# Attention output products by token tiles with gated weights, and x added by VectorE

### What is the reference?

```python
mod = (silu(c) @ wmod).reshape(B, 6, 1, -1)
sa, ca, ga, sb, cb, gb = (mod[:, i] for i in range(6))
ga = (2 * (ga >= 0) - 1) * maximum(abs(ga), 0.25)      # gb likewise
h = layernorm(x) * (1 + ca) + sa
q, k, v = shape(h @ Wq), shape(h @ Wk), shape(h @ Wv)
w = softmax(q @ k.T + rel_emb[bucket])                 # per head
x = x + ga * (concat_heads(w @ v) @ Wo)
h = layernorm(x) * (1 + cb) + sb
top1 = argmax(h @ gate_w.T)
routed = sum(relu((h * onehot[e]) @ w1[e] + b1[e]) @ w2[e] + b2[e] for e in range(2))
x = x + gb * (routed + relu(h @ sw1 + sb1) @ sw2 + sb2)
```

### Which lines change?

The products of all pairs are made token-major, four tiles of 128 columns each, into one bank (`WOUT`); the last pair's second half goes to a bank of its own. GpSimd multiplies each pair's part of Wo by the gate, spread over the partitions by a product before pair 2's scores. VectorE adds the banks to x in SBUF, and the second normalisation reads x there. In the FFN, the second half's turn, modulation and routing come one or two steps later. The gate is computed in fewer steps and before pair 1.

```diff
 def row_tile(ph, t):
-    return (x if ph == 0 else RESID_BANKS[2 * t // TPB])[:, t * P:t * P + P]
+    return x[:, t * P:t * P + P]
...
+def gate_output_weights(n):                       # GpSimd
+    o = n * PAIR_COLS + WO
+    pool.wait_ge(gate_row_done, 1)
+    pool.wait_ge(*pair_loaded(n, WO))
+    pool.tensor_tensor(w_raw[:, o:o + P], w_raw[:, o:o + P], gate_row[:, :], ALU.mult).then_inc(wo_gated, 1)
...
 lower_parts(it, 0)
+for n in {0: (), 1: (0, 1), LAST - 1: (LAST - 1, LAST)}.get(it, (it,)):
+    gate_output_weights(n)
...
 last_lower_part(1, 1, 0)
+inverse_std(1, 0)
 last_lower_part(1, 1, 1)
-inverse_std(1, 0)
...
+act.wait_ge(gates_ready, 1)                       # ScalarE, before pair 1
+act.activation(gate_diag[:, 0:P], ident, ACT.Copy, scale=gates[:, 0:1]).then_inc(diag_done, 1)
 for it in range(1, LAST):
...
+    if it == 1:
+        act.wait_ge(spread_gate, 1)
+        act.activation(gate_row[:, :], TURN[:, 0:P], ACT.Copy).then_inc(gate_row_done, 1)
...
-act.wait_ge(wo_done, PAIRS - 2)
-for half in HALVES:
-    act.activation(attn_T[:, half], WOUT[:, half], ACT.Copy, scale=gates[:, 0:1]).then_inc(attn_out, 1)
...
-if j == 4:
-    keep_residual(0)                              # ScalarE, x from its bank
-if j == 8:
+if j == 9:
     modulate_hi(1, 1, 3, 4)
-if j == 10:
-    keep_residual(1)
...
+def add_to_x(attention, cols):                    # VectorE
+    dve.tensor_tensor(x[:, cols], attention[:, cols], x[:, cols], ALU.add).then_inc(x_summed, 1)
...
 def last_row_stats(half):
     dve.wait_ge(resid, half + 1)
+    if half == 0:
+        add_to_x(WOUT, LEFT)
+        dve.wait_ge(x_summed, 1)
+    else:
+        dve.wait_ge(x_summed, 2)
+        add_to_x(RIGHT_BANK, RIGHT)
+        dve.wait_ge(x_summed, 3)
     tile_stats(1, 2 * half)
...
 scaled_context(LAST - 1, 0)
-gate_out_weights()
...
 last_lower_part(1, 1)
+add_to_x(WOUT, RIGHT)
 normalise_rows(1, (0, 1))
...
-if j == 8:
+if j == 9:
     modulated_rows(1, 1, 3, 4)
-if j == 9:
+if j == 10:
     modulated_lo(1, 1, 2)
-if j == 11:
+if j == 13:
     mask(1, 0, 0)
     mask(1, 0, 1)
...
-def out_product(n):                               # TensorE
-    pe.matmul(WOUT[:, :], w_raw[:, o:o + P], ctxT[:, :], start=n == 0, stop=n == LAST - 2).then_inc(wo_done, 1)
+def token_product(n, tiles=range(TPB)):
+    source, o = (ctxT if n < LAST else last_ctxT), n * PAIR_COLS + WO
+    pe.wait_ge(wo_gated, n + 1)
+    if n < LAST:
+        pe.wait_ge(ctx_out, n + 1)
+    for t in tiles:
+        cols, right = slice(t * P, t * P + P), n == LAST and t >= TPB // 2
+        mm = pe.matmul((RIGHT_BANK if right else WOUT)[:, cols], source[:, cols], w_raw[:, o:o + P],
+                       start=n == 0 and t == 0 or right and t == TPB // 2, stop=n == LAST and t == tiles[-1])
+    return mm
...
 last_scores(0, 0, 0)
-out_product(LAST - 2)
 last_scores(0, 0, 1)
+token_product(LAST - 2)
...
 attend(LAST - 1, 1, BACK)
-keep_x(0)
 last_scores(0, 1, 0)
 last_scores(0, 1, 1)
-keep_x(1)
-add_attention(0)
 turn_context(LAST - 1)
 last_scores(0, 1, 2)
 last_scores(0, 1, 3)
-add_attention(1)
-pe.wait_ge(ctx_out, LAST)
-token_product(LAST - 1, 0)
 last_scores(1, 0, 1)
 last_scores(1, 0, 2)
+token_product(LAST - 1)
 attend_last(0)
 last_scores(1, 0, 3)
 last_scores(1, 0, 0)
-token_product(LAST - 1, 1)
 turn_last_context(0)
...
+if j == CHUNKS:                                   # TensorE, in up(j)
+    pe.wait_ge(ln[1]["lo"], 2)
...
-if j == 8:
+if j == 9:
     turn_rows(1, 1)
-if j == 11:
-    pe.wait_ge(masked, 4)
+if j == 13:
+    pe.wait_ge(x_summed, 2)
     pe.wait_ge(ln[1]["hi"], 2)
     pe.wait_ge(ln[1]["lo"], 2)
     gate_passes(1, ("hi", "lo"))
```

More of the change, by code:

```diff
@@ L192, in adaln_program @@
         ctxT = sb("ctxT", [P, S])
-        attn_T = sb("attn_T", [P, S])
         last_ctxT = sb("last_ctxT", [P, S])
@@ L215, in adaln_program @@
         gate_diag = sb("gate_diag", [P, 3 * P])
+        gate_row = sb("gate_row", [P, P])
         out_rows = sb("out_rows", [P, 2 * P])
-        wo_gated = sb("wo_gated", [P, 2 * P])
         gates = sb("gates", [P, 6])
@@ L268, in adaln_program @@
                   "norm_done", "ctxT_done", "ctx_out", "wo_done"))
+        gate_step_done = sem("gate_step_done")
         y_scaled = sem("y_scaled")
-        diag_done, spread_gate, wo_ready = sem("diag_done"), sem("spread_gate"), sem("wo_ready")
-        attn_out, resid, x_kept = sem("attn_out"), sem("resid"), sem("x_kept")
+        diag_done, spread_gate, gate_row_done, wo_gated = map(
+            sem, ("diag_done", "spread_gate", "gate_row_done", "wo_gated"))
+        resid, x_summed = sem("resid"), sem("x_summed")
         gate_done, masked, up_done, hid_done, hid_lo_done, down_done, y_done = map(
@@ L298, in adaln_program @@
         LAST_PV = (PROJ, PV)
-        RESID_BANKS = (bank[3], bank[2])
-        GATE_BANK, MOE_BANKS = WOUT, (PV, TURN)
+        GATE_BANKS, MOE_BANKS = (bank[3], WOUT), (PV, TURN)
+        RIGHT_BANK = bank[2]
         UP_BANKS = (bank[0], bank[1], PROJ)
@@ L644, in residual_with_bias @@
             def residual_with_bias(half):
-                pool.wait_ge(x_kept, half + 1)
+                pool.wait_ge(ln[1]["xn"], 2 * half + 2)
                 pool.wait_ge(rows_copied, 1)
@@ L798, in _ @@
                     act.wait_ge(ffn_ready, 1)
-                    for i, scale in enumerate((gates[:, 0:1], gates[:, 1:2], b2g[:, 0:1])):
+                    for i, scale in enumerate((gates[:, 1:2], b2g[:, 0:1]), 1):
                         act.activation(gate_diag[:, i * P:i * P + P], ident, ACT.Copy, scale=scale).then_inc(diag_done, 1)
@@ L836, in last_context_out @@
                 act.activation(last_ctxT[:, HALVES[half]], TURN[:, HALVES[half]], ACT.Copy).then_inc(last_ctx_out, 1)
-            def keep_residual(half):
-                act.wait_ge(ln[1]["xn"], 2 * half + 2)
-                act.activation(x[:, HALVES[half]], RESID_BANKS[half][:, HALVES[half]], ACT.Copy).then_inc(x_kept, 1)
             act.wait_ge(pv_done, 2 * LAST - 1)
             last_exponentials(0, 0, HALF_ORDER[0])
-            act.wait_ge(wo_ready, 1)
-            act.activation(out_rows[:, :], TURN[:, P:3 * P], ACT.Copy).then_inc(rows_copied, 1)
-            act.wait_ge(wo_done, PAIRS - 2)
-            for half in HALVES:
-                act.activation(attn_T[:, half], WOUT[:, half], ACT.Copy, scale=gates[:, 0:1]).then_inc(attn_out, 1)
+            act.wait_ge(spread_gate, 2)
+            act.activation(out_rows[:, :], TURN[:, 0:2 * P], ACT.Copy).then_inc(rows_copied, 1)
             last_exponentials(0, 1, HALF_ORDER[0][:2])
@@ L915, in gates_from_mod @@
                 dve.wait_ge(mod_out, 1)
-                dve.tensor_scalar(size, raw, -1.0, None, ALU.mult)
-                dve.tensor_scalar(sign, raw, 0.0, 2.0, ALU.is_ge, ALU.mult)
+                dve.tensor_scalar(sign, raw, 0.0, 2.0, ALU.is_ge, ALU.mult).then_inc(gate_step_done, 1)
+                dve.scalar_tensor_tensor(size, raw, -1.0, raw, ALU.mult, ALU.max).then_inc(gate_step_done, 1)
                 dve.tensor_scalar(mod[:, 4:5], mod[:, 4:5], 1.0, None, ALU.add)
[L919 to L925, removed]
+                dve.wait_ge(gate_step_done, 1)
+                dve.tensor_scalar(sign, sign, -1.0, None, ALU.add).then_inc(gate_step_done, 1)
+                dve.wait_ge(gate_step_done, 3)
+                dve.scalar_tensor_tensor(gates[:, 0:2], size, 0.25, sign, ALU.max, ALU.mult).then_inc(gates_ready, 1)
             dve.memset(idle[:, :], 0.0).then_inc(idle_filled, 1)
@@ L1022, in v_lo_part @@
                                   ALU.subtract).then_inc(qkv_lo, 1)
[L1024 to L1031, removed]
             def pv_tiles(n, hh):
@@ L1080, in _ @@
             v_lo_part(2)
+            gates_from_mod()
             for it in range(1, LAST - 1):
                 scaled_context(it - 1, 0)
-                if it == 3:
-                    gates_from_mod()
                 band(it, 0, 0)
@@ L1161, in mask @@
                 src = (hT_hi, hT_lo)[k]
-                dve.scalar_tensor_tensor(xm[:, o + cols.start:o + cols.stop], GATE_BANK[:, cols], 0.0, src[:, cols],
+                dve.scalar_tensor_tensor(xm[:, o + cols.start:o + cols.stop], GATE_BANKS[half][:, cols], 0.0, src[:, cols],
                                          ALU.is_gt if e == 1 else ALU.is_le, ALU.mult).then_inc(masked, 1)
@@ L1215, in _ @@
                     normalise_rows(1, (2, 3))
-                if j == 8:
+                if j == 9:
                     modulated_rows(1, 1, 3, 4)
-                if j == 9:
+                if j == 10:
                     modulated_lo(1, 1, 2)
-                if j == 11:
+                if j == 13:
                     mask(1, 0, 0)
                     mask(1, 0, 1)
-                if j == 14:
+                if j == 15:
                     mask(1, 1, 0)
                     mask(1, 1, 1)
-                if j == 16:
+                if j == 17:
                     output_rows(0)
@@ L1343, in rough_scores @@
```

(32 more changed lines are left out.)

### What did one profiled run look like?

The page is one execution under the profiler, slowest core; times in us unless marked ns, Lnnn a source line. Parts: engine busy times, 40 slices in busy tenths (PEclk is TensorE's granted clock), DMA queues, the critical chain, the costliest instruction groups (busy, mean ns, idle before and its releaser), DMA issues.

```text
span 143.5 us, 4117 instructions; the slowest of 8 cores (141.1 to 143.5 us)
## 1 busy us (share of the span) xinstructions
PE 130.3 (91%) x1479; PEld 79.6 (55%) x1479; DVE 111.4 (78%) x253; ACT 86.6 (60%) x267; POOL 90.5 (63%) x118
## 2 busy tenths in 40 slices
PE   6989999899999995999999999998979976998990
PEld 2343353474465563446565554734758854887990
DVE  0867979988997998599699889888566656966942
ACT  4235558748674692567569676885747451865760
POOL 1417047894895696479769759898994667253130
PEclk9999999999999999999999999999999999999999
DMA  4795899877326896961850770572000000000011
GB/s 117 210 196 177 192 194 217 195 197 157 95 62 137 187 129 188 234 202 42 183 92 3 165 126 25 123 134 55 1 5 0 5 0 0 5 2 2 7 37 37
DMA packets 11349, 14.82 MB, mean 103 GB/s; under 512 B 1408, under 2 KB 7968, under 8 KB 11328
## 3 DMA queue, kind: packets, MB, share of 16 engines
q1 hardware_dynamic: 11040, 14.33, 46.7%
q10 hardware_dynamic: 288, 0.23, 0.7%
HBM read 7.69 MB, written 0.55 MB: 57 GB/s over the span
## 4 chain that ended last, share of the span: by engine, by line
PE 52%; DVE 19%; DMA 9%; ACT 7%; issue 6%; POOL 3%; SPq 2%; POOLq 1%; DVEq 0%; ACTq 0%
DVE row_max L991 8%; PE twin L1235 5%; PE twin L1376 5%; PE twin L1365 4%; DMA op_b<-max_row 4%; DMA exp_bias<-bias_scratch 3%; PE twin L1481 3%; PE twin L1409 3%; PE twin L1410 3%; PE twin L1411 3%; PE twin L1347 2%; DVE probs L1001 2%; ACT probs L722 2%; PE twin L1475 2%; DMA far_scratch<-far_stage 2%
## 5 line engine op out<-in xcount | busy, mean ns | idle before, releaser
L581 POOL TENSOR_TENSOR probs_lo<-probs 128x512 f16<-128x512 f32 x55 | 57.0, 1049 | 17.0 <-DVE probs L1001 16.7
L722 ACT ACTIVATE probs<-twin 128x294 f32<-128x294 f32 (+2 forms) x84 | 22.8, 308 | 20.3 <-PE twin L1376 19.7
L991 DVE TENSOR_REDUCE row_max<-twin 128x2 f32<-128x1024 f32 x28 | 34.0, 1216 | 0.4 <-PE twin L1347 0.4
L1001 DVE TENSOR_TENSOR probs<-twin,exp_bias 128x218 f32<-128x218 f32 (+1 forms) x56 | 23.8, 427 | 9.4 <-ACT twin L724 8.5
L1409 PE MATMUL twin<-v_hi,probs 128*128 128x65 f16 x224 | 23.2, 195 | 0.0
L1410 PE MATMUL twin<-v_lo,probs 128*128 128x64 f16 x224 | 23.1, 193 | 0.0
L1411 PE MATMUL twin<-v_hi,probs_lo 128*128 128x65 f16 x224 | 23.0, 193 | 0.0
L1376 PE MATMUL twin<-op_b 81*128 81x512 f16 x56 | 21.3, 381 | 1.6 <-DMA op_b<-max_row 1.6
L1409 PEld LDWEIGHTS twin<-v_hi,probs 128*128 128x128 bf16 x224 | 20.4, 97 | 3.7 <-issue 2.5
L724 ACT ACTIVATE twin<-twin 128x218 f32<-128x218 f32 (+1 forms) x56 | 22.1, 394 | 0.0
L1365 PE MATMUL twin<-op_a 128*128 128x512 f16 x56 | 21.2, 379 | 0.5 <-ACT probs L722 0.3
(11 more groups left out here) (175 smaller groups left out, 310.2 us busy)
## 6 DMA issues: line engine op xcount, KB each, us to landing
op_a<-parts SPq DMA_DIRECT2D x32, 128.0 KB, 2.5
exp_bias<-bias_scratch SPq DMA_DIRECT2D x8, 308.0 KB, 5.1
op_b<-parts SPq DMA_DIRECT2D x16, 128.0 KB, 2.5
w_raw<-in_w SPq DMA_DIRECT2D x7, 256.0 KB, 7.0
w_raw<-in_w SPq DMA_DIRECT2D x2, 768.0 KB, 7.1
x<-in_x SPq DMA_DIRECT2D x1, 256.0 KB, 3.6
w_raw<-in_w SPq DMA_DIRECT2D x2, 128.0 KB, 5.3
op_b<-const_keyrows SPq DMA_DIRECT2D x1, 256.0 KB, 7.7
```

The costliest lines, as they stand in the source:

```text
L581: pool.tensor_tensor(probs_lo[:, o:o + S], probs[:, o:o + S], probs[:, o:o + S].bitcast(BF16)[:, 1:2 * S:2], ALU.subtract).then_inc(lo_poo ...
L722: outside = act.activation(probs[:, o + a:o + b], st_bank(kt)[:, a:b], ACT.Exp)
L991: dve.reduce_max(row_max[:, t:t + TPB + 1:TPB], s_twin(n, t)[:, :].rearrange("p (h c) -> p h c", c=S), AXX).then_inc(top_done, 2)
L1001: dve.tensor_tensor(probs[:, o + q0:o + q1], st_bank(kt)[:, q0:q1], exp_bias[:, g2 - c0:g2 - c0 - (q1 - q0):-1], ALU.mult).then_inc(band_d ...
```

### What were the times without the change?

| What | Before |
|---|---|
| Time, median of 3 runs | 145.7 us (144.52 to 146.35) |
| Profiled execution, its time | 145.29 us |
| Its span on the slowest core, core 2 | 143.5 us |
| Spans of the 8 cores | 141.1 to 143.5 us |
| Busy: TensorE, VectorE, GpSimd, ScalarE | 130.3, 111.4, 90.5, 86.6 us |
| Granted TensorE clock | full in all stages |
| TensorE busy, 100 to 110 us | 9.19 of 10 us |
| TensorE busy, 110 to 115 us | 4.96 of 5 us |
| TensorE busy, 115 to 120 us | 3.43 of 5 us |
| TensorE busy, 120 to 125 us | 4.16 of 5 us |
| TensorE busy, 125 to 130 us | 4.30 of 5 us |
| TensorE busy, 130 to 140 us | 9.96 of 10 us |

### Did it help?

Change in run time: +3.7%.

The changed kernel takes 150.66 us (median of 4 runs, 150.32 to 153.41) against 145.72 us before: a ratio of 1.037, 95% interval 1.031 to 1.043. It is slower by about 5 us; 144.6 us had been forecast.

What follows compares the result with a forecast made beforehand. TensorE was taken to bound the kernel from the last head pair on. Minus 0.9, 0.3 and 0.4, plus 0.4 and 0.4, gave about 0.8 us less, and the diagonal 0.2 us more: 144.6 us, range 142.9 to 146.4 us.

Steps and rivals of the forecast that it cites:

- One of the two additions is hidden: Last pair: adding x on VectorE takes 0.42 us per half; GpSimd's earlier inverse deviation should hide one, so 0.4 us charged.
- TensorE bounds the kernel from the last pair on: Last head pair to the end: TensorE is the limit, busy 4.96 us of the 5 us from 110 us.
- 0.9 of the 1.8 us of identity products come back: Last pair on TensorE: removing identity products and attention-sum additions frees 1.8 us, of which 0.9 us is gained.
- 0.3 us for VectorE's gating: Last pair: VectorE no longer gates two weight tiles, 0.41 us on the chain, counted as 0.3 us gained.
- A token product fills the wait before the next turn: Last pair on TensorE: a token product runs while TensorE waits ahead of the next turn; no size of its own.
- The gate steps ahead of pair 1: Loop: with GpSimd's eight gate products, they might delay each of six iterations by 0.3 us; counted only against the forecast.
- the counter-case: Strongest opposite way: loop delayed 0.3 us in six iterations, both additions on the path, about 147 us; no separate chance given.
- Four token tiles cost 0.4 us more in all: Pair products: four tiles replace one wide product of 0.86 us, adding 0.05 to 0.15 us six times, say 0.4 us.
- 0.2 us for the diagonal: ScalarE loses one of three diagonals; a further gain of 0.2 us beyond the 0.8 us sum.
- The later FFN steps win 0.4 us: FFN: TensorE idles 0.7 us from 125 to 130 us; moving steps later should win 0.4 us of it.

### Why was the prediction wrong?

The forecast was 144.6 us with the change a little faster; the measured 150.66 us lies above its range. The main cause is what the change puts on VectorE ahead of the second normalisation. With the gate steps moved to an earlier place and pair 6's product split in two halves again, the kernel took 148.72 us. With the three additions to x also left out, and the normalisation reading PSUM, it took 144.42 us. (That kernel leaves x out of the layer: it prices the additions and cannot replace the change.) Of these 4.3 us, 2.2 us are on the path at full clock: the last pair fell from 18.4 to 17.3 us and the FFN behind it from 20.6 to 19.5 us. The profiled executions of the two, with core 3 the slowest in both, differ by 4.1 us: these 2.2 us, 1.2 us by which the half clock made the FFN longer, and 0.7 us ahead of the last pair, where both kernels do the same work. Without the additions no core's clock fell there.

- **One of the two additions is hidden; charge 0.4 us.** This step failed most. Both additions of 128x256 stood in full on the chain of waits (0.44 and 0.41 us). The earlier inverse deviation on GpSimd hid neither. On core 0 it began behind the statistics, which the first addition had put off, and it was done at 118.87 us, 0.8 us before VectorE came to the second addition. From there on VectorE's own order set the normalisation: that second addition is for the second half's tokens and stands ahead of the first half's normalisation only by its place in the program. The second half has one more addition in the FFN. The change of source, from PSUM to SBUF, was not priced at all: the pair of normalisations took 1.31 us where it had taken 0.73 us. The run that left the additions out also changed the source, so no run separates the two; the split rests on the trace.
- **TensorE bounds the kernel from the last pair on.** The premise was too broad. The figure of 4.96 us in 5 us holds from 110 to 115 us; from 115 to 120 us TensorE was busy for only 3.43 us, and there the chain of waits ran over the statistics on VectorE (115.83 us) and the inverse deviation on GpSimd (117.75 us). The change took work off TensorE ahead of that stretch and put work on VectorE within it.
- **0.9 of the 1.8 us of identity products come back.** They are worth half of that in the stage. With these products alone taken out of the kernel before, the last pair fell by 0.4 us, and the time did not move (ratio 1.000, 0.995 to 1.004). The reason given was right: TensorE waited 0.79 us for VectorE's scaled rows, where 0.7 us had been foreseen. The gain left over was too large all the same.
- **0.3 us for VectorE's gating.** VectorE let TensorE go on 0.27 us sooner in the last pair's third score product. But the gating had only moved: GpSimd's two products of 0.46 us stood ahead of the lower parts of pair 6's exponentials, TensorE's products with v waited 0.63 us for these, and pair 6's scaled rows came 0.5 us later than before. This is read from the traces, alike on all cores; no run put the gating back alone.
- **A token product fills the wait before the next turn.** That describes the kernel before. The change takes the product of pair 6 out of two waits and puts all of it, 0.89 us, in front of the attention product with which the path goes on. Put back in two halves, it took the last pair from 19.3 to 18.4 us and the time to 148.80 us.
- **The gate steps ahead of pair 1** appeared only as part of the counter-case, together with GpSimd's products, at 0.3 us in each of six iterations. It was one wait of 1.45 us on TensorE, behind ScalarE's wait of 1.23 us for the gates. Moved to an earlier place, the same steps won 1.35 us there and cost about 0.4 us where they went, and the time was 149.61 us.
- **Four token tiles cost 0.4 us more in all.** It was half of that: 0.89 against 0.86 us, and the loop's period went from 11.83 to 11.87 us, some 0.2 us in six iterations. In the loop GpSimd's gate products cost nothing beyond this.
- **0.2 us for the diagonal.** The stretch from pair 2 to the last pair became 0.5 us shorter, but that came from VectorE's gate steps, which left the iteration between the turns of pairs 3 and 4 (12.3 to 11.87 us).
- **The later FFN steps win 0.4 us.** With the additions out, the FFN took 19.5 us against 19.7 us before: 0.2 us.
- **The clock had no term.** It was full in every slice before, and the forecast added work to a stretch that already had waits without asking what the clock would do. On one core TensorE was busy for 1.36, 1.30 and 1.10 us of three successive 2 us windows, and then ran at half clock for 3.4 us. That the waits bring the falls is argued from where they come; no run changed the waits and nothing else.

The rival, that the work taken off TensorE had itself kept the clock up, is not the main cause. The kernel before kept its clock in the last pair without those products. Put back into the changed kernel as work that nobody reads, they stopped the earlier falls but not the later ones, and the kernel took 151.15 us.

It stays open how the two smaller cures share the clock's part: the gate steps moved gave 1.05 us, pair 6's product split gave 1.9 us, and both together 1.9 us. The slowest core sets the time of all, and runs of one and the same of these kernels differ by up to 3 us.

### What carries over to other kernels?

Work on the engine that looks busiest may be filling a wait; before counting it as a gain, find what the next instruction there waits for, and ask the same of each piece that is moved. Work that moves to another engine has not gone: the gating that VectorE lost came back as a wait for GpSimd. An addition that goes from TensorE to VectorE costs its full length if the statistics and the normalisation stand right behind it, and the operand's new home can change the speed of its readers. On eight cores, added waits can cost more than their length once the clock of one core falls.

### What did the runs show of the hardware?

The clock fell in different stretches on different cores of the same execution, and on some not at all, though the waits ahead were the same. In the first 8.2 us of the changed kernel's last pair all eight cores had waits of 0.49, 0.63, 0.78 and 0.96 us, to within 0.02 us; the clock fell behind them on cores 1, 3, 4 and 6 alone. Distances on a core thus come in steps: 19.3 or 20.8 to 21.0 us for the last pair of the changed kernel. Only the cores at full clock show what an edit does to the path.

The normalisation of 128x128 from SBUF varied threefold, as the summary of its line on core 0 of the changed kernel has it (nanoseconds, smallest, median and largest):

```profile
L896 DVE TENSOR_SCALAR xn<-x,mean_var,rstd x8: 332/413/1059, 7.0 to 129.1; 128x128 f32<-128x128 f32 x8
```

From PSUM the same operation took 396 to 411 ns on core 0 of the kernel before and of the one without the additions. The slowest from SBUF, in the first half's normalisation, lay beside a GpSimd operation that began just before it and ended just before it did:

```profile
120.24 1.06 DVE L896 TENSOR_SCALAR xn<-x,mean_var,rstd 128x128 f32<-128x128 f32 x1
120.17 1.05 POOL L603 TENSOR_TENSOR w_lo<-w_raw 128x512 f16<-128x512 f32 x1
```

The two of the second half (0.74 and 0.65 us) began and ended beside GpSimd's work in the same way. The Trainium skill, in "SBUF — State Buffer", section "Who interferes with whom", says that a scalar operation of VectorE between SBUF operands can use the port pair that it shares with GpSimd, and that whichever engine comes second then waits for the whole instruction of the other. The trace agrees as far as it goes: the slow ones stand beside GpSimd's work, and those from PSUM, which also stand beside it, are not slow. One of 332 ns, at 119.99 us, began while a GpSimd operation was still recorded as running, 0.2 us before that one's end. No run here tried it by itself.
